# Adjacency product in float32r parts: row blocks taken in pairs, matmuls in turn into two PSUM banks, x loaded in smaller pieces

## The chip, the cores and the metric

One core of one Trainium2 chip. The metric is the device time of the whole kernel in microseconds. Before the change the median of three runs is 742.42 us (741.99 to 742.5).

## What is computed

x is 8192 x 128, adj is 8192 x 8192, both float32. Cut to what matters:

```python
agg = relu((adj @ x) @ W_agg)                 # W_agg is 128 x 128
s = sigmoid(w)[:, None]                       # one gate for each of 8192 rows
y = s * agg + (1.0 - s) * x
out = layernorm(x + y, axis=-1)               # over the 128 features, eps 1e-5
```

Nearly all work is in adj @ x. The 256 MB of adj are read from HBM once.

## The kernel before, in words

**Tiling.** adj's 8192 rows are cut into 16 blocks of 512 rows. For each block TensorE goes through 64 chunks of 128 nodes. A chunk's x tile (128 x 128) is the stationary operand, the chunk's piece of adj (128 nodes x 512 rows of the block, transposed on the host) is the moving one, and y_acc (features x 512 rows) accumulates in one PSUM bank over the whole block. Two banks of y_acc are used, one for even blocks and one for odd ones (`parity`).

**Three products.** Both operands are split into a high part that is rounded to float32r and a low part that is the rest. Each chunk takes three matmuls (L485 to L490): x_high with adj_high, x_high with adj_low, x_low with adj_high. So there are 16 x 64 x 3 = 3072 main matmuls of 512 columns, 192 in a block.

**Who makes the parts.** Four chunks form a group of 1 MB, loaded by one DMA of SyncE's queue into one of 8 slots (L156). ScalarE copies a group to adj_high (L210), VectorE subtracts to adj_low (L337), both into a ring of 4 groups. ScalarE may write a ring place when PE has used the group that was there (`group_used`, L226); PE waits for `low_ready` (L474); SyncE may load into a slot when VectorE has read it (`low_ready`, L154). A block is 16 groups of 12 matmuls. x is split in the same way, by L235 and L353, while block 0 is computed: its 4 MB come in 8 pieces of 8 chunks (512 KB) in the same queue, one ahead of each two groups (L178), through two staging slots. Rows of 2 KB make up such a transfer.

**What follows a block.** While block b is multiplied, the block before it is finished, at steps that are written out by hand (L52 to L60), each ahead of the group of that number: at group 4 ScalarE copies y_acc to y_t (L244) and PE multiplies it by W_agg in four tiles (L458, the second product, float32, into four banks of agg); at group 8 ScalarE applies relu and gate (L258); at 9 VectorE mixes in the residual (L364); at 10 come the statistics (L373 to L390); at 12 ScalarE's root (L263), at 13 VectorE's inversion (L399 to L414), at 14 ScalarE's normalization (L270), at 15 the store from ScalarE's queue (L277). The residual x_high + x_low of the next block is made by GpSimd (L517) into a single tile, as soon as the mix has read the one before. y_t, rows, stats and the small tiles exist once.

**Loops and ends.** PE writes out blocks 0 and 1 and then loops 7 times over two blocks (L497); ScalarE does alike and writes out the last two blocks. VectorE loops over single blocks (L439). In the last block the last four groups are split in two pieces, and the last load is in two pieces (L195). In the tail block 15 is finished: the copy and the second product in two halves, gates and mix tile by tile, normalization shared between ScalarE (two tiles) and VectorE (two, L449), the last store from SyncE (L201).

Of the kernel before, what the change touches and what calls it, by code (L numbers as in the profile page):

```python
# [5 lines left out]
F32 = mybir.dt.float32  # L6
# [16 lines left out]
GROUP_CHUNKS = 4  # L23
GROUP = GROUP_CHUNKS * BLOCK
# [3 lines left out]
EDGE = 2  # L28

LOAD_GROUPS = 1  # L30
LOAD_CHUNKS = LOAD_GROUPS * GROUP_CHUNKS
LOAD = LOAD_CHUNKS * BLOCK
LOADS = CHUNKS // LOAD_CHUNKS
SLOTS = 8
SLOT_ROUNDS = LOADS // SLOTS
assert BLOCKS % 2 == 0 and GROUPS % RING == 0 and LOADS % SLOTS == 0


X_CHUNKS = 8
X_PIECES = CHUNKS // X_CHUNKS  # L40
X_SLOTS = 2

X_FIRST = 2

X_GROUPS = X_CHUNKS // GROUP_CHUNKS
X_AHEAD_OF = X_GROUPS // LOAD_GROUPS

COPY_AT = RING  # L52
PRODUCT_AT = RING
GATE_AT = 2 * RING
MIX_AT = 2 * RING + 1
STATS_AT = 2 * RING + 2
ROOT_AT = 3 * RING
INVERT_AT = 3 * RING + 1
NORMALIZE_AT = 3 * RING + 2
STORE_AT = 3 * RING + 3  # L60

def build(nc, adj_loads, x_rows, gate_w, w_agg, out_rows):
    with ExitStack() as ctx:  # L65
# [10 lines left out]
        adj_raw = sbuf("adj_raw", [P, SLOTS, LOAD])  # L76
# [3 lines left out]
        x_stage = sbuf("x_stage", [P, X_SLOTS, X_CHUNKS, D])  # L80
# [9 lines left out]
        rows = sbuf("rows", [P, TILES, D])  # L90
# [17 lines left out]
        y_acc = psum("y_acc", [D, 2, BLOCK])  # L108
# [5 lines left out]
        last_piece_landed = semaphore("last_piece_landed")  # L114
# [3 lines left out]
        out_stored = semaphore("out_stored")  # L118
# [30 lines left out]
        @block.sync  # L149
        def _(sp):  # L150

            def free_slot(round_, slot):

                sp.wait_ge(low_ready, LOAD_CHUNKS * (SLOTS * (round_ - 1) + slot + 1))  # L154

            def load(round_, slot):  # L156
                sp.dma_start(adj_raw[:, slot, :], adj_loads[round_ * SLOTS + slot])\  # L157
                  .then_inc(adj_landed[slot], 16)

            def load_pieces(round_, slot, cut, first_landed):  # L160
                n = round_ * SLOTS + slot
                sp.dma_start(adj_raw[:, slot, 0:cut], adj_loads[n, :, 0:cut])\  # L162
                  .then_inc(first_landed, 16)
                sp.dma_start(adj_raw[:, slot, cut:LOAD], adj_loads[n, :, cut:LOAD])\  # L164
                  .then_inc(adj_landed[slot], 16)
# [11 lines left out]
            for n in range(LOADS):  # L177
                if n % X_AHEAD_OF == 0:  # L178
                    load_x(n // X_AHEAD_OF)
                if n == 0:  # L180
                    load_pieces(0, 0, EDGE * BLOCK, first_piece_landed)
                    continue
                if n >= SLOTS:
                    free_slot(n // SLOTS, n % SLOTS)
                load(n // SLOTS, n % SLOTS)
            end = BLOCKS * SLOT_ROUNDS - 1
            with sp.Fori(SLOT_ROUNDS, end) as r:
                for s in range(SLOTS):
                    free_slot(r, s)
                    load(r, s)  # L190
            for s in range(SLOTS - 1):
                free_slot(end, s)
                load(end, s)
            free_slot(end, SLOTS - 1)
            load_pieces(end, SLOTS - 1, LOAD - EDGE * BLOCK, last_piece_landed)  # L195

            sp.wait_ge(normed_ready, BLOCKS)
            sp.wait_ge(last_normed_ready, 1)  # L200
            sp.dma_start(out_rows[LAST], rows[:, :, :].rearrange("p t d -> p (t d)"))\  # L201
              .then_inc(out_stored, 16)

            sp.wait_ge(out_stored, 16 * BLOCKS)

        @block.scalar
        def _(act):
            def split_high(ring_slot, slot, part_of, first, end):
                raw = part_of * GROUP_CHUNKS
                nc.scalar.activation(adj_high[:, ring_slot, first * BLOCK:end * BLOCK],  # L210
                                     adj_raw[:, slot, (raw + first) * BLOCK:(raw + end) * BLOCK],
                                     ACT.Copy).then_inc(high_ready, end - first)

            def split_group(b, g, has_before, in_pieces=False, early=None,
                            ends_load=True):
                n, part_of = divmod(g, LOAD_GROUPS)
                round_ = b * SLOT_ROUNDS + n // SLOTS
                slot = n % SLOTS
                if early is not None:

                    act.wait_ge(early, 16)
                else:
                    act.wait_ge(adj_landed[slot], 16 * (round_ + 1))
                if has_before:

                    act.wait_ge(group_used, RING * (b * ROUNDS + g // RING - 1) + g % RING + 1)  # L226
                split_high(g % RING, slot, part_of, 0, EDGE if in_pieces else GROUP_CHUNKS)
                if in_pieces:
                    if early is not None and ends_load:
                        act.wait_ge(adj_landed[slot], 16 * (round_ + 1))  # L230
                    split_high(g % RING, slot, part_of, EDGE, GROUP_CHUNKS)

            def split_x_high(n, first=0, end=X_CHUNKS):
                act.wait_ge(x_landed[n % X_SLOTS], 16 * (n // X_SLOTS + 1))
                nc.scalar.activation(x_high[:, n * X_CHUNKS + first:n * X_CHUNKS + end, :],  # L235
                                     x_stage[:, n % X_SLOTS, first:end, :], ACT.Copy)\
                  .then_inc(x_high_ready, end - first)


            def copy_y(b, parity, first, end):  # L240


                act.wait_ge(group_used, GROUPS * (b + 1))
                nc.scalar.activation(y_t[:, first:end, :].rearrange("d t p -> d (t p)"),  # L244
                                     y_acc[:, parity, first * P:end * P], ACT.Copy)\
                  .then_inc(y_copied, end - first)


            def gate_agg(b, first_block, tile_by_tile=False):
                if not first_block:  # L250

                    act.wait_ge(out_stored, 16 * b)
                if not tile_by_tile:
                    act.wait_ge(agg_ready, TILES * (b + 1))
                for t in range(TILES):
                    if tile_by_tile:
                        act.wait_ge(agg_ready, TILES * b + t + 1)
                    nc.scalar.activation(rows[:, t, :], agg[:, t, 0:D], ACT.Relu,  # L258
# [8 lines left out]
            def normalize(b, tiles):  # L267
                act.wait_ge(rstd_ready, b + 1)
                for t in range(tiles):
                    last = nc.scalar.activation(rows[:, t, :], rows[:, t, :], ACT.Identity,  # L270
                                                scale=rstd[:, t:t + 1], bias=shift[:, t:t + 1])
                last.then_inc(normed_ready, 1)

            def store(b):

                act.wait_ge(normed_ready, b + 1)
                act.dma_start(out_rows[b], rows[:, :, :].rearrange("p t d -> p (t d)"))\  # L277
                   .then_inc(out_stored, 16)

            def stream_block(b, parity, first_block=False, last_block=False):
                for g in range(GROUPS):
                    if g == COPY_AT:
                        copy_y(b - 1, 1 - parity, 0, TILES)
                    if g == GATE_AT:
                        gate_agg(b - 1, first_block)
                    if g == ROOT_AT:
                        root(b - 1)
                    if g == NORMALIZE_AT:  # L290
                        normalize(b - 1, TILES)
                    if g == STORE_AT:
                        store(b - 1)
                    ends = last_block and g >= GROUPS - RING
                    last_load = last_block and g >= GROUPS - LOAD_GROUPS
                    split_group(b, g, True, in_pieces=ends,
                                early=last_piece_landed if last_load else None,
                                ends_load=g == GROUPS - 1)
# [3 lines left out]
            for g in range(GROUPS):  # L302
                if g % X_GROUPS == 0:
                    split_x_high(g // X_GROUPS, 0, X_FIRST if g == 0 else X_CHUNKS)
                if g == 1:
                    split_x_high(0, X_FIRST, X_CHUNKS)
                split_group(0, g, g >= RING, in_pieces=g == 0,
                            early=first_piece_landed if g == 0 else None)
# [237 lines left out]
```

## Time and profile before

| | |
|---|---|
| time, median of 3 runs | 742.42 us |
| time of the profiled execution | 742.09 us |
| its span, first to last instruction | 740.3 us |
| TensorE matmul busy | 97% of the span |
| TensorE weight load busy | 80% |
| VectorE busy | 87% |
| ScalarE busy | 75% |
| GpSimd busy | 7% |
| moved by DMA | 277.08 MB, mean 374 GB/s |
| main matmuls, weight loads for them | 3072, 3072 |

The 1.8 us between span and time lie around the profiled instructions. Matmuls are pipelined: a record of 0.39 us overlaps the next ones, so the pace is read from the starts and not from the busy time. In a timeline line the columns are start in us from the span's start, duration in us (of all records together where several are merged), engine, line, operation, output<-inputs, shape, count, and in brackets the idle time before it and what ended it.

### The profile page before, as it was taken

To read this page: it belongs to the slowest core of one execution; us is meant where nothing else is said; L and a number is where in the kernel's file an instruction comes from. 1 tells how busy PE (TensorE), PEld (TensorE's weight loads), DVE (VectorE), ACT (ScalarE), POOL (GpSimd) and SP (SyncE) were. 2 spreads that over 40 slices of the span, in tenths; PEclk is the share of its full clock that TensorE was granted. 3 is DMA by queue.
4 is the path that set the end of the run, shared out by engine and by line. 5 is a ranking of instruction groups with operands and counts; after the bars stand their busy time and mean duration, and the time that the engine had idled before them with its cause. 6 is when DMAs were issued, how large, how long until landed. Compare 5 with 4: busy or idle time off the path is not lost.

```text
span 740.3 us, 10346 instructions
## 1 busy us (share of the span) xinstructions
PE 716.6 (97%) x3200; PEld 591.7 (80%) x3200; DVE 646.7 (87%) x594; ACT 551.6 (75%) x433; POOL 50.6 (7%) x20
## 2 busy tenths in 40 slices
PE   4989999999999999999999999999999999999995
PEld 3767888888888888888888888888888888888884
DVE  5889998999989899898999989899898999889894
ACT  5877887776877777777776877777777776877772
POOL 0000100101010010100101010010100101010010
PEclk9999999999999999999999999999999999999998
DMA  8999999999999999999999999999999999999920
GB/s 349 414 417 421 421 422 421 421 422 379 381 407 352 415 371 383 374 380 424 341 407 359 380 418 358 406 373 386 371 369 425 363 389 371 387 404 363 407 107 14
DMA packets 41931, 277.08 MB, mean 374 GB/s; under 512 B 4672, under 2 KB 4800, under 8 KB 9408
## 3 DMA queue, kind: packets, MB, share of 16 engines
q1 hardware_dynamic: 39472, 272.91, 92.3%
q10 hardware_dynamic: 2448, 4.03, 1.4%
q8 instruction: 6, 0.10, 0.1%
q14 instruction: 5, 0.04, 0.0%
HBM read 272.73 MB, written 4.19 MB: 374 GB/s over the span
## 4 chain that ended last, share of the span: by engine, by line
PE 91%; DMA 5%; DVE 2%; ACT 1%; issue 1%; SPq 1%; ACTq 0%; DVEq 0%
PE y_acc L487 89%; DMA adj_raw<-adj_loads 5%; PE agg L458 2%; ACT adj_high L210 1%; DVE adj_low L337 1%; DVE x_low L353 0%; SPq L172 0%; SPq L157 0%; DVE rows L364 0%; DVE stats L373 0%; ACT rows L270 0%; SPq L162 0%; SPq L164 0%; ACT y_t L244 0%; ACTq L65 0%
## 5 line engine op out<-in xcount | busy, mean ns | idle before, releaser
L337 DVE TENSOR_TENSOR adj_low<-adj_raw,adj_high 128x2048 fp32r<-128x2048 f32 (+1 forms) x261 | 579.7, 2251 | 72.1 <-ACT adj_high L210 70.7
L210 ACT ACTIVATE adj_high<-adj_raw 128x2048 fp32r<-128x2048 f32 (+1 forms) x261 | 488.3, 1883 | 144.9 <-PE y_acc L487 131.4
L487 PE MATMUL y_acc<-adj_high,x_high 128*128 128x512 f32 x1024 | 401.7, 392 | 15.4 <-DVE adj_low L337 15.4
L487 PE MATMUL y_acc<-adj_low,x_high 128*128 128x512 f32 x1024 | 399.5, 390 | 0.0
L487 PE MATMUL y_acc<-adj_high,x_low 128*128 128x512 f32 x1024 | 399.5, 390 | 0.0
L487 PEld LDWEIGHTS y_acc<-adj_high,x_high 128*128 128x128 f32 x1024 | 192.8, 188 | 59.0 <-issue 17.1
L487 PEld LDWEIGHTS y_acc<-adj_high,x_low 128*128 128x128 f32 x1024 | 192.8, 188 | 40.2
L487 PEld LDWEIGHTS y_acc<-adj_low,x_high 128*128 128x128 f32 x1024 | 192.8, 188 | 39.4
L517 POOL TENSOR_TENSOR residual<-x_high,x_low 128x512 f32<-128x512 f32 x16 | 50.4, 3152 | 658.9 <-DVE rows L364 604.2
L270 ACT ACTIVATE rows<-rows,shift,rstd 128x128 f32<-128x128 f32 x62 | 25.7, 484 | 26.1 <-DVE shift L414 26.1
L364 DVE SCALAR_TENSOR_TENSOR rows<-residual,keep,rows 128x128 f32<-128x128 f32 x64 | 18.1, 346 | 7.0 <-ACT rows L258 7.0
L458 PEld LDWEIGHTS agg<-weights,y_t 128*128 128x128 f32 x128 | 16.7, 191 | 2.2 <-issue 1.0
L258 ACT ACTIVATE rows<-agg,gate 128x128 f32<-128x128 f32 x64 | 17.9, 362 | 0.4 <-PE agg L458 0.4
L458 PE MATMUL agg<-weights,y_t 128*128 128x128 f32 x128 | 16.9, 275 | 0.6 <-ACT y_t L244 0.6
L353 DVE TENSOR_TENSOR x_low<-x_stage,x_high 128x1024 fp32r<-128x1024 f32 (+2 forms) x9 | 9.9, 1101 | 6.2 <-ACT x_high L235 6.2
L244 ACT ACTIVATE y_t<-y_acc 128x512 f32<-128x512 f32 (+1 forms) x17 | 9.3, 553 | 7.3 <-PE y_acc L487 7.3
L373 DVE BATCH_NORM_STATS2 stats<-rows 128x6 f32<-128x128 f32 x64 | 13.8, 279 | 0.0
L235 ACT ACTIVATE x_high<-x_stage 128x1024 fp32r<-128x1024 f32 (+2 forms) x9 | 8.5, 949 | 0.0
L263 ACT ACTIVATE std<-variance,eps 128x4 f32<-128x4 f32 x16 | 4.5, 280 | 2.2 <-DVE variance L390 2.2
L381 DVE TENSOR_TENSOR mean_gap<-stats 128x4 f32<-128x4 f32 x16 | 5.6, 349 | 0.6
L235 ACT ACT_TABLE_LOAD x1 | 1.3, 1283 | 5.3 <-DMA x_stage<-x_rows 5.3
L408 DVE TENSOR_SCALAR factor<-product 128x4 f32<-128x4 f32 x16 | 2.7, 170 | 0.6
(20 smaller groups left out, 29.9 us busy)
## 6 DMA issues: line engine op xcount, KB each, us to landing
adj_raw<-adj_loads SPq DMA_DIRECT2D x254, 1024.0 KB, 7.4
x_stage<-x_rows SPq DMA_DIRECT2D x8, 512.0 KB, 8.4
out_rows<-rows ACTq DMA_DIRECT2D x15, 256.0 KB, 6.6
adj_raw<-adj_loads SPq DMA_DIRECT2D x4, 512.0 KB, 5.9
out_rows<-rows SPq DMA_DIRECT2D x1, 256.0 KB, 2.0
weights<-w_agg ACTq DMA_DIRECT2D x1, 64.0 KB, 4.8
gate_logits<-gate_w ACTq DMA_DIRECT2D x1, 32.0 KB, 3.6
```

The costliest lines, as they stand in the source:

```text
L210: nc.scalar.activation(adj_high[:, ring_slot, first * BLOCK:end * BLOCK], adj_raw[:, slot, (raw + first) * BLOCK:(raw + end) * BLOCK], ACT ...
L235: nc.scalar.activation(x_high[:, n * X_CHUNKS + first:n * X_CHUNKS + end, :], x_stage[:, n % X_SLOTS, first:end, :], ACT.Copy)\
L244: nc.scalar.activation(y_t[:, first:end, :].rearrange("d t p -> d (t p)"), y_acc[:, parity, first * P:end * P], ACT.Copy)\
L258: nc.scalar.activation(rows[:, t, :], agg[:, t, 0:D], ACT.Relu, scale=gate[:, b, t:t + 1]).then_inc(gated_ready, 1)
L270: last = nc.scalar.activation(rows[:, t, :], rows[:, t, :], ACT.Identity, scale=rstd[:, t:t + 1], bias=shift[:, t:t + 1])
L337: nc.vector.tensor_tensor(adj_low[:, g % RING, part], adj_raw[:, n % SLOTS, (raw + first) * BLOCK:(raw + end) * BLOCK], adj_high[:, g % RI ...
L353: nc.vector.tensor_tensor(x_low[:, part, :], x_stage[:, n % X_SLOTS, first:end, :], x_high[:, part, :].bitcast(F32), ALU.subtract)\
L364: last = nc.vector.scalar_tensor_tensor(rows[:, t, :], residual[:, t, :], keep[:, b, t:t + 1], rows[:, t, :], ALU.mult, ALU.add)
L373: last = nc.vector.bn_stats(stats[:, t, :], rows[:, t, :])
L458: nc.tensor.matmul(agg[:, t, 0:D], y_t[:, t, :], weights[:, :], start=True, stop=True).then_inc(agg_ready, 1)
L487: last = nc.tensor.matmul(y_acc[:, parity, :], x_part[:, chunk, :], adj_part[:, g % RING, part], start=(chunk == 0 and n == 0), stop=(chun ...
L517: nc.gpsimd.tensor_tensor(residual[:, :, :], x_high[:, tiles, :].bitcast(F32), x_low[:, tiles, :].bitcast(F32), ALU.add)\
```

## The change

Two blocks are now one stream. A group holds two chunks of two blocks (again 1 MB and 12 matmuls), the host lays adj out accordingly, and a stream has 32 groups. Each x tile is used for both blocks in a row, matmul by matmul: x_high with adj_high of the one and of the other block, then x_high with both adj_low, then x_low with both adj_high. y_acc has four banks: two for the pair in work, two for the pair before. The finishing steps of the pair's first block are at groups 4 to 15 of the next stream, those of the second at 18 to 29; the two blocks use different `rows` tiles (the second is x's first staging slot) and different semaphores for their stores. x comes in 16 pieces of 4 chunks (256 KB), through four staging slots; one still comes ahead of each two groups. PE and ScalarE write out streams 0 and 1 and loop three times over two streams, that is four blocks; VectorE loops over single streams. Nothing is split in pieces at the end, and in the tail both blocks of the last pair are finished. The diff, cut to its core:

```diff
-GROUP_CHUNKS = 4
-GROUP = GROUP_CHUNKS * BLOCK
+PAIR = 2
+STREAMS = BLOCKS // PAIR
+GROUP_CHUNKS = 2
+GROUP = GROUP_CHUNKS * PAIR * BLOCK
...
-X_CHUNKS = 8
-X_SLOTS = 2
-X_FIRST = 2
+X_SLOTS = 4
+X_GROUPS = TILES // GROUP_CHUNKS
...
+EARLY = Steps(copy=4, product=4, gate=8, mix=9, stats=10, root=12, invert=13, normalize=14, store=15)
+LATE = Steps(copy=18, product=18, gate=22, mix=23, stats=24, root=26, invert=27, normalize=28, store=29)
...
-        rows = sbuf("rows", [P, TILES, D])
+        rows = (sbuf("rows", [P, TILES, D]), x_stage[:, 0, :, :])
...
-        y_acc = psum("y_acc", [D, 2, BLOCK])
+        y_acc = psum("y_acc", [D, 2, PAIR, BLOCK])
...
             def load_x(n):
                 if n >= X_SLOTS:
-                    sp.wait_ge(x_low_ready, X_CHUNKS * (n - X_SLOTS + 1))
-                b0, b1 = n * X_CHUNKS // TILES, (n + 1) * X_CHUNKS // TILES
-                sp.dma_start(
-                    x_stage[:, n % X_SLOTS, :, :].rearrange("p (b t) d -> p b (t d)", t=TILES),
-                    x_rows[b0:b1].rearrange("b p n -> p b n"))\
+                    sp.wait_ge(x_low_ready, TILES * (n - X_SLOTS + 1))
+                sp.dma_start(x_stage[:, n % X_SLOTS, :, :].rearrange("p t d -> p (t d)"), x_rows[n])\
                   .then_inc(x_landed[n % X_SLOTS], 16)
...
# ScalarE, the tail
-            copy_y(LAST, 1, 0, TILES // 2)
-            copy_y(LAST, 1, TILES // 2, TILES)
-            gate_agg(LAST, False, tile_by_tile=True)
+            copy_y(STREAMS, 0, 1)
+            gate_agg(LAST - 1, 0)
+            copy_y(STREAMS, 1, 1)
+            gate_agg(LAST, 1)
+            root(LAST - 1)
+            normalize(LAST - 1, 0, TILES)
+            store(LAST - 1, 0)
             root(LAST)
-            normalize(LAST, TILES // 2)
+            normalize(LAST, 1, TILES // 2)
...
# VectorE, the tail
-            mix(LAST, tile_by_tile=True)
-            moments(LAST)
-            invert(LAST)
+            for side, b in enumerate((LAST - 1, LAST)):
+                mix(b, side)
+                moments(b, side)
+                invert(b)
...
# TensorE
+            def multiply(s, g, half, first_group=False):
+                for c in range(GROUP_CHUNKS):
+                    chunk = g * GROUP_CHUNKS + c
+                    if first_group:
+                        pe.wait_ge(low_ready, c + 1)
+                    elif c == 0:
+                        pe.wait_ge(low_ready, CHUNKS * s + chunk + GROUP_CHUNKS)
                     for n, (x_part, adj_part) in enumerate(
                             ((x_high, adj_high), (x_high, adj_low), (x_low, adj_high))):
-                        last = nc.tensor.matmul(y_acc[:, parity, :], x_part[:, chunk, :],
-                                                adj_part[:, g % RING, part],
-                                                start=(chunk == 0 and n == 0),
-                                                stop=(chunk == CHUNKS - 1 and n == 2))
-                    if c == GROUP_CHUNKS - 1:
-                        last.then_inc(group_used, 1)
+                        for side in range(PAIR):
+                            at = (c * PAIR + side) * BLOCK
+                            last = nc.tensor.matmul(y_acc[:, half, side, :], x_part[:, chunk, :],
+                                                    adj_part[:, g % RING, at:at + BLOCK],
+                                                    start=(chunk == 0 and n == 0),
+                                                    stop=(chunk == CHUNKS - 1 and n == 2))
+                last.then_inc(group_used, 1)
...
-            with pe.Fori(1, BLOCKS // 2) as pair:
-                stream_block(2 * pair, 0, 2)
-                stream_block(2 * pair + 1, 1, 2)
+            with pe.Fori(1, STREAMS // 2) as q:
+                pe.wait_ge(y_copied, TILES * PAIR * (2 * q - 1))
+                stream(2 * q, 0)
+                pe.wait_ge(y_copied, TILES * PAIR * 2 * q)
+                stream(2 * q + 1, 1)
```

## Rows read from the trace of the kernel before

**Rows 1.** The page, part 1: busy time, share of the span, instructions.

```profile
PE 716.6 (97%) x3200; PEld 591.7 (80%) x3200; DVE 646.7 (87%) x594; ACT 551.6 (75%) x433; POOL 50.6 (7%) x20
```

**Rows 2.** The page, part 5: weight loads for the second product of each chunk.

```profile
L487 PEld LDWEIGHTS y_acc<-adj_low,x_high 128*128 128x128 f32 x1024 | 192.8, 188 | 39.4
```

**Rows 3.** The timeline of PE around the start of block 6.

```profile
286.24 0.39 PE L487 MATMUL y_acc<-adj_high,x_low 128*128 128x512 f32 x1
286.47 0.39 PE L487 MATMUL y_acc<-adj_high,x_high 128*128 128x512 f32 x1
286.70 0.39 PE L487 MATMUL y_acc<-adj_low,x_high 128*128 128x512 f32 x1
```

**Rows 4.** The timeline of PE around the second product in block 6.

```profile
297.35 1.05 PE L458 MATMUL agg<-weights,y_t 128*128 128x128 f32 x8
298.16 0.48 PE L487 MATMUL y_acc<-adj_high,x_high 128*128 128x512 f32 x1
298.47 0.40 PE L487 MATMUL y_acc<-adj_low,x_high 128*128 128x512 f32 x1
```

**Rows 5.** The timeline of PE in the first group.

```profile
10.42 0.63 PE L487 MATMUL y_acc<-adj_high,x_low 128*128 128x512 f32 x1
10.85 0.63 PE L487 MATMUL y_acc<-adj_high,x_high 128*128 128x512 f32 x1
```

**Rows 6.** The timeline of ScalarE in block 0: groups 2, 8, 9, 10, 14.

```profile
14.36 1.92 ACT L210 ACTIVATE adj_high<-adj_raw 128x2048 fp32r<-128x2048 f32 x1 [0.96 <-DMA adj_raw<-adj_loads]
...
33.32 1.92 ACT L210 ACTIVATE adj_high<-adj_raw 128x2048 fp32r<-128x2048 f32 x1 [0.97 <-issue]
35.81 1.92 ACT L210 ACTIVATE adj_high<-adj_raw 128x2048 fp32r<-128x2048 f32 x1 [0.57 <-DMA adj_raw<-adj_loads]
...
39.65 1.92 ACT L210 ACTIVATE adj_high<-adj_raw 128x2048 fp32r<-128x2048 f32 x1 [0.97 <-issue]
...
53.49 1.92 ACT L210 ACTIVATE adj_high<-adj_raw 128x2048 fp32r<-128x2048 f32 x1 [0.97 <-issue]
```

**Rows 7.** The timeline of PE: first matmuls of groups 8 and 14 and of block 1.

```profile
37.78 0.47 PE L487 MATMUL y_acc<-adj_high,x_high 128*128 128x512 f32 x1 [0.24 <-DVE adj_low L337]
...
58.78 0.47 PE L487 MATMUL y_acc<-adj_high,x_high 128*128 128x512 f32 x1 [1.43 <-DVE adj_low L337]
...
64.34 0.39 PE L487 MATMUL y_acc<-adj_high,x_high 128*128 128x512 f32 x1
```

**Rows 8.** The timeline of GpSimd and of VectorE (groups 14 and 15).

```profile
55.19 1.29 POOL L517 TENSOR_TENSOR residual<-x_high,x_low 128x512 f32<-128x512 f32 x1 [54.74 <-DVE x_low L353]
```

```profile
55.52 5.32 DVE L337 TENSOR_TENSOR adj_low<-adj_raw,adj_high 128x2048 fp32r<-128x2048 f32 x2 [0.41 <-ACT adj_high L210]
```

**Rows 9.** DMA queues: instruction queue of 38:44 us, then all queues of 190:690 us.

```profile
q8 instruction: 1, 0.02, 1.1%
```

```profile
q1 hardware_dynamic: 25914, 188.75, 95.6%
q10 hardware_dynamic: 1669, 3.03, 1.6%
```

**Rows 10.** The timeline of all engines in the tail, and a normalization of block 14.

```profile
730.51 0.39 PE L487 MATMUL y_acc<-adj_high,x_low 128*128 128x512 f32 x1
730.99 0.66 ACT L244 ACTIVATE y_t<-y_acc 128x256 f32<-128x256 f32 x2 [7.30 <-PE y_acc L487]
...
731.52 1.13 PE L458 MATMUL agg<-weights,y_t 128*128 128x128 f32 x8 [0.62 <-ACT y_t L244]
732.08 1.14 ACT L258 ACTIVATE rows<-agg,gate 128x128 f32<-128x128 f32 x4 [0.43 <-PE agg L458]
732.56 1.14 DVE L364 SCALAR_TENSOR_TENSOR rows<-residual,keep,rows 128x128 f32<-128x128 f32 x4 [6.97 <-ACT rows L258]
...
735.38 0.30 ACT L263 ACTIVATE std<-variance,eps 128x4 f32<-128x4 f32 x1 [2.16 <-DVE variance L390]
...
736.79 0.16 DVE L414 SCALAR_TENSOR_TENSOR shift<-mean_sum,rstd 128x4 f32<-128x4 f32 x1
```

```profile
718.25 1.65 ACT L270 ACTIVATE rows<-rows,shift,rstd 128x128 f32<-128x128 f32 x4 [1.54 <-DVE shift L414]
```

More of the change, by code:

```diff
@@ L27, with build @@
 ROUNDS = GROUPS // RING
[L28 to L33, printed above, removed]
-SLOTS = 8
-SLOT_ROUNDS = LOADS // SLOTS
-assert BLOCKS % 2 == 0 and GROUPS % RING == 0 and LOADS % SLOTS == 0
-X_CHUNKS = 8
-X_PIECES = CHUNKS // X_CHUNKS
-X_SLOTS = 2
-X_FIRST = 2
[L45 to L64, printed above, removed]
+SLOTS = 8
+SLOT_ROUNDS = GROUPS // SLOTS
+assert GROUPS % RING == 0 and GROUPS % SLOTS == 0
+X_SLOTS = 4
+X_GROUPS = TILES // GROUP_CHUNKS
+Steps = namedtuple("Steps", "copy product gate mix stats root invert normalize store")
+EARLY = Steps(copy=4, product=4, gate=8, mix=9, stats=10, root=12, invert=13, normalize=14, store=15)
+LATE = Steps(copy=18, product=18, gate=22, mix=23, stats=24, root=26, invert=27, normalize=28, store=29)
+def build(nc, adj_groups, x_rows, gate_w, w_agg, out_rows):
     with ExitStack() as ctx:
@@ L186, in _ @@
-            end = BLOCKS * SLOT_ROUNDS - 1
-            with sp.Fori(SLOT_ROUNDS, end) as r:
+                    sp.wait_ge(x_low_ready, TILES * (n - X_SLOTS + 1))
+                sp.dma_start(x_stage[:, n % X_SLOTS, :, :].rearrange("p t d -> p (t d)"), x_rows[n])\
+                  .then_inc(x_landed[n % X_SLOTS], 16)
+            for g in range(GROUPS):
+                if g % X_GROUPS == 0:
+                    load_x(g // X_GROUPS)
+                if g == 0:
+                    load_first()
+                    continue
+                if g >= SLOTS:
+                    free_slot(g // SLOTS, g % SLOTS)
+                load(g // SLOTS, g % SLOTS)
@@ L190, in _ @@
                     load(r, s)
[L191 to L195, printed above, removed]
             sp.wait_ge(normed_ready, BLOCKS)
             sp.wait_ge(last_normed_ready, 1)
-            sp.dma_start(out_rows[LAST], rows[:, :, :].rearrange("p t d -> p (t d)"))\
-              .then_inc(out_stored, 16)
-            sp.wait_ge(out_stored, 16 * BLOCKS)
+            sp.dma_start(out_rows[LAST], rows[LAST % 2].rearrange("p t d -> p (t d)"))\
+              .then_inc(out_stored[LAST % 2], 16)
@@ L206, in _, with split_high @@
+            for parity in (0, 1):
+                sp.wait_ge(out_stored[parity], 16 * BLOCKS // 2)
         @block.scalar
         def _(act):
[L208 to L211, printed above, removed]
+            def split_high(ring_slot, slot, first, end):
+                part = slice(first * PAIR * BLOCK, end * PAIR * BLOCK)
+                nc.scalar.activation(adj_high[:, ring_slot, part], adj_raw[:, slot, part],
@@ L283, in stream_block, with stream @@
+            def stream(s, half, first_pair=False):
                 for g in range(GROUPS):
[L284 to L298, printed above, removed]
+                    for side, at in enumerate((EARLY, LATE)):
+                        b = PAIR * (s - 1) + side
+                        if g == at.copy:
+                            copy_y(s, side, 1 - half)
+                        if g == at.gate:
+                            gate_agg(b, side, has_stored=not first_pair)
+                        if g == at.root:
+                            root(b)
+                        if g == at.normalize:
+                            normalize(b, side, TILES)
+                        if g == at.store:
+                            store(b, side)
@@ L438, in _ @@
             dve.wait_ge(keep_ready, 1)
[L439 to L445 removed]
+            with dve.Fori(1, STREAMS) as s:
+                stream(s)
+            for side, b in enumerate((LAST - 1, LAST)):
+                mix(b, side)
+                moments(b, side)
+                invert(b)
             dve.wait_ge(rstd_ready, BLOCKS)
             for t in range(TILES // 2, TILES):
[L449 to L450 removed]
+                last = nc.vector.tensor_scalar(rows[1][:, t, :], rows[1][:, t, :],
+                                               rstd[:, t:t + 1], shift[:, t:t + 1],
+                                               ALU.mult, ALU.add)
             last.then_inc(last_normed_ready, 1)
@@ new lines, in multiply, with stream @@
+                last.then_inc(group_used, 1)
+            def stream(s, half, first_pair=False):
+                for g in range(GROUPS):
+                    for side, at in enumerate((EARLY, LATE)):
+                        if g == at.product:
+                            end_block(PAIR * (s - 1) + side, side == 1 or not first_pair)
+                    multiply(s, g, half)
+            for g in range(GROUPS):
+                if g % X_GROUPS == 0:
+                    pe.wait_ge(x_low_ready, GROUP_CHUNKS * g + TILES)
+                multiply(0, g, 0, first_group=g == 0)
```

229 lines of the change are left out of this document (93 added, 136 removed).

## The prediction

> **What bounds the kernel now.** I read the page first: TensorE is busy for 97% of the span, more than any other engine [rows 1]. Busy time says little about pipelined matmuls, so the next view is the timeline of PE, read by starts. Around 286 us they are 0.227 us apart, and 0.227 us again across 286.47 [rows 3]. That row is the first matmul of a block: the second product at 297.35 [rows 4] stands behind 4 groups of 12 matmuls, 48 x 0.2267 = 10.88 us earlier. There the bank changes and the accumulation restarts, and nothing changes in the spacing. So a block costs 192 x 0.2267 = 43.53 us, plus its second product: 297.35 to 298.16 is 0.81 us, and the next step is 0.31 instead of 0.23 [rows 4], so 0.90 us in all.
>
> From 64.34 us on [rows 7] this adds up without a gap: 64.34 + 15 x (43.53 + 0.90) - 0.23 = 730.56, against 730.51 for the last main matmul [rows 10]. So between block 1 and the end PE alone sets the time. Left are the front (block 0 ends at 64.34, though its 192 matmuls are 43.5 us of work) and the tail (740.3 - 730.51 = 9.79 us).
>
> The front waits for data. ScalarE starts the high parts of an even group at 33.32 and 39.65, of the odd one between at 35.81 [rows 6]. So 1 MB takes 2.49 us, and a pair of groups with its 0.5 MB piece of x takes 6.33 us, 1.35 of them for x. PE wants a pair every 24 x 0.2267 = 5.44 us and loses 0.89 us in each. From ScalarE's start of an even group to PE's first matmul on it are 37.78 - 33.32 = 4.46 us [rows 6, 7].
>
> **The change, part by part.**
> 1. *x tile used twice in a row, two banks in turn.* The number of matmuls stays 3072, and their shapes stay. The old order already runs two matmuls in a row on the same x_high tile (high and low part of adj), and the trace has 1024 weight loads for the second of them [rows 2], with the same 0.227 us between starts [rows 3]. So reuse neither removes a load nor shortens a step; the bank change at 286.47 doesn't either. Cost and gain: 0. The bound upwards is also the row at the block boundary, one changed bank at no extra time. The bound downwards stands under the rivals.
> 2. *x in 256 KB pieces, one for each two groups, as before one of 512 KB for each two.* Per matmul x is now loaded half as fast: a pair of groups takes 2 x 2.49 + 0.67 = 5.65 us, still more than PE's 5.44. By half pieces, group 2 can be split at 14.36 - 2 x 0.675 = 13.01 [rows 6], and group 2k (of 32) starts on PE at 13.01 + 4.46 + 5.65 x (k - 1), for k = 15 at 96.6. PE's own pace would bring it there near 93.5, so the data decide. I check the same sum on the kernel before: 14.36 + 6 x 6.33 + 4.46 = 56.8 for group 14, but PE starts it at 58.78 [rows 7]. Of the missing 2.0 us, 1.2 is a late landing: ScalarE starts that group at 53.49, not at 52.34 [rows 6]; in that stretch the instruction queue loads 16 KB [rows 9]. The other 0.83 us is GpSimd's first residual at 55.19, beside which two subtractions of 2.29 us take 5.32 with what lies between [rows 8]. I keep both: 96.6 + 1.2 + 0.83 = 98.6, plus two groups and a restart, 5.52, gives 104.1 for the end of the first two blocks. Before it is 64.34 + 43.53 = 107.9. Gain: 3.75 us. Bounds: without the late landing 4.9; with three of them instead of one 1.4 (the stretch that waits for data and passes through written-out code is now two blocks long).
> 3. *Start.* The first x piece is half as long (-0.67 us) and its first copy larger (+0.2). As PE waits for data behind it, this is inside part 2 and worth nothing by itself. The table load and gate of group 4 are in the same place in both.
> 4. *Middle.* 14 blocks of matmuls and 14 second products lie behind block 1 before; 14 blocks and 14 products after, the product of block 14 being moved from the last stream to the tail, and that of block 0 from before that point to behind it. So one product less lies ahead of the last main matmul: -0.90. ScalarE, VectorE and the second products do the same work per 16 groups at steps 4 to 15 and 18 to 29; copies still wait for work that is over. The stores alternate between two tiles, which only loosens a wait. What covers them all is that PE has no gap.
> 5. *Last group in pieces dropped.* The last groups have long landed; PE shows no gap there: 0.
> 6. *Tail.* Two blocks finish in it instead of one, through one y_t and one residual. From the last main matmul's start, in us by [rows 10]: copy at 0.48 for 0.6 (two halves take 0.66), product at 1.2, all four tiles at 2.4 (1.13 for eight records and an issue), gates to 3.55 (1.14). ScalarE then copies block 15 to 4.1, its product runs 4.2 to 5.35, gates to 6.55. VectorE mixes block 14 from 3.6; mix to root is 735.38 - 732.56 = 2.82, so 6.4, but root 14 stands behind the gates of 15: 6.55. Root to shift is 1.57: 8.1. Mix 15 stands behind that on VectorE: 8.15 + 2.82 + 1.57 = 12.55, and from shift's end (736.95) to the end are 3.35: 15.9 us, against 9.79. Normalizing and storing block 14 (1.65 for four tiles, then an issue) ends near 10.3 on ScalarE, before root 15 is wanted at 11.0. GpSimd's residual of block 15 waits for mix 14 (4.75) and then takes 1.3 us alone, so it hides behind invert 14. Cost: +6.1 us. Bounds: 5 if copies and gates overlap better, 7.5 if little does.
>
> Sum: -3.75 - 0.90 + 6.1 = +1.45 us. The profiled span becomes 741.75, its own time 742.09 + 1.45 = 743.5. The median of the runs is 0.33 above that of the profiled one, so 742.42 + 1.45 = 743.9.
>
> **Rivals.**
> *A faster step on PE.* For: at 10.42 and 10.85 the step is 0.427 us [rows 5], what 512 columns take at 1.2 GHz, while at 2.4 GHz it is 0.2267 and not 0.2133. Something adds 13 ns only at the full clock, and writing one bank again and again might be it. Against: rows 2 and 3. If the pairing removed all of it, 3072 x 13.3 ns = 41 us would go: about 703; if half, 723. The Trainium skill (TensorE: Matmul & The Clock Gate, on the time between back-to-back matmuls) gives 215.7 ns for 512 columns at the full clock; by it the kernel would come to an estimated 710. The trace differs from it here, with 226.7 ns. Chance 0.06.
> *A longer tail.* Its place is between mix 14 and mix 15. GpSimd's residual took 1.29 us at 55.19, but a VectorE instruction beside it became 0.83 longer [rows 8]; here that would be the moments of block 14, which feed root 14 and all behind it. If residual 15 takes over 3.4 us it also ends later than 8.15 and holds mix 15 itself. That is the point from which it decides. Price 0.8, with a second late landing in the front 2.0: 744.7 to 745.9, slower. Chance 0.14.
> *Code loaded again in the loop.* The loop bodies of PE and ScalarE hold four blocks instead of two. Before, no instruction queue appears between 190 and 690 us [rows 9], so the body stays loaded. If the doubled one doesn't, there are two returns, each with at most a load of code exposed: nothing where queued matmuls cover it, 6 us (about two groups and a bit of PE's work) where they don't. At 3 us for each of the two returns: about 749.9. The Trainium skill (Runtime: NRT & Kernel Launch) gives PE's instruction RAM as 128 KiB, or 2048 instructions; the new body is 4 x 200 matmuls with as many loads, 1600, plus waits, which would just fit. No row here shows that limit. Chance 0.05.
> *Smaller pieces of x don't land sooner* (a cost for each transfer, not for each byte): then the pair stays at 6.33 us for 15 pairs, up to 10 us more, 754. Against: the pieces keep their row length. This is the case in which the change doesn't do what it says. Chance 0.04.
> *A better front and tail*: no late landing (-1.2) and a tail of 5 instead of 6.1: 741.6, or a little under. For: only one such landing was seen. Chance 0.11.
>
> **How the numbers follow.** 0.2% (about 1.5 us, what a measurement of this kernel can tell from no change) lies at 740.9 and 743.9. The forecast, 0.60, is at the upper edge: 0.33 within, 0.27 above. Slower also are the tail, the code and the pieces (0.14 + 0.05 + 0.04), 0.50 in all. The better front splits 0.05 within and 0.06 below, and the faster step adds 0.06 below: 0.38 and 0.12. The range goes from the good end (no late landing, short tail, a bit of luck: 740.8) to three late landings with the longer tail (743.9 + 2.4 + 0.8, and a little for the middle: 747.8); it leaves out the faster step, the reload and the uncut pieces, 0.15.
>
> **What would show it.** Right: steps of 0.227 us on PE whether the bank or x tile changes or not; 3072 weight loads; the third block's first matmul near 104; last main matmul near 725.9; 15.9 us behind it, with mix 15 directly behind shift 14. Wrong: steps under 0.22 (first rival), gaps on PE at the loop's returns with instruction loads behind 200 us, even groups of the first stream split every 6.3 us, or residual 15 as what releases mix 15.

## The result and the profile after

The changed kernel takes 745.07 us (median of 7 runs, 744.78 to 745.53) against 742.39 for the kernel before in the same rounds: 1.0036 times as long, 95% interval 1.0027 to 1.0045. It is 2.7 us slower. The profiled execution took 745.09 us, its span 742.5.

The page of the kernel after, parts 1, 3 and 5: busy time, the instruction queues, and the weight loads for x_high with the low part of adj.

```profile
PE 717.9 (97%) x3200; PEld 592.2 (80%) x3200; DVE 647.8 (87%) x597; ACT 552.2 (74%) x435; POOL 48.6 (7%) x20
...
q8 instruction: 12, 0.20, 0.1%
q14 instruction: 7, 0.06, 0.0%
...
L439 PEld LDWEIGHTS y_acc<-adj_low,x_high 128*128 128x128 f32 x1024 | 192.8, 188 | 40.4
```

Nothing has moved against [rows 1, 2]: as many weight loads, of the same length. Each x tile is loaded again for the second block. The timeline of PE in the middle shows the pace; the records are merged in pairs here, since two neighbours now have the same name.

```profile
286.01 0.61 PE L439 MATMUL y_acc<-adj_high,x_high 128*128 128x512 f32 x2
286.46 0.62 PE L439 MATMUL y_acc<-adj_low,x_high 128*128 128x512 f32 x2
```

Two matmuls take 286.46 - 286.01 = 0.45 us; over the twelve that start from 723.02 on, up to the one at 725.74, it is 2.72 / 12 = 0.2267 us each. That is the step of [rows 3], though every matmul goes to the other bank. The middle is as it was. The front and the tail are not. In the front, ScalarE's starts on groups 2, 8, 10, 12, 22 and 30:

```profile
13.29 1.91 ACT L183 ACTIVATE adj_high<-adj_raw 128x2048 fp32r<-128x2048 f32 x1 [0.72 <-DMA adj_raw<-adj_groups]
...
30.25 1.92 ACT L183 ACTIVATE adj_high<-adj_raw 128x2048 fp32r<-128x2048 f32 x1 [0.73 <-issue]
...
35.88 1.92 ACT L183 ACTIVATE adj_high<-adj_raw 128x2048 fp32r<-128x2048 f32 x1 [0.71 <-issue]
...
42.22 1.92 ACT L183 ACTIVATE adj_high<-adj_raw 128x2048 fp32r<-128x2048 f32 x1 [1.40 <-issue]
...
70.63 1.92 ACT L183 ACTIVATE adj_high<-adj_raw 128x2048 fp32r<-128x2048 f32 x1 [0.88 <-issue]
...
93.27 1.92 ACT L183 ACTIVATE adj_high<-adj_raw 128x2048 fp32r<-128x2048 f32 x1 [0.71 <-issue]
```

A pair of groups takes 35.88 - 30.25 = 5.63 us (6.33 in [rows 6]), and the late landing is back, 0.7 us in size: 42.22 instead of 41.5. At the end of the first stream PE waits once more, for group 30, and the second stream starts at 104.22 (timeline of PE; then of VectorE and GpSimd at the same place):

```profile
97.16 0.61 PE L439 MATMUL y_acc<-adj_high,x_low 128*128 128x512 f32 x2
98.70 0.70 PE L439 MATMUL y_acc<-adj_high,x_high 128*128 128x512 f32 x2 [0.93 <-DVE adj_low L298]
...
104.22 0.62 PE L439 MATMUL y_acc<-adj_high,x_high 128*128 128x512 f32 x2
```

```profile
95.29 3.27 DVE L298 TENSOR_TENSOR adj_low<-adj_raw,adj_high 128x2048 fp32r<-128x2048 f32 x1 [0.26 <-ACT adj_high L183]
```

```profile
95.11 1.29 POOL L479 TENSOR_TENSOR residual<-x_high,x_low 128x512 f32<-128x512 f32 x1 [94.67 <-DVE x_low L305]
```

Without the second product, the kernel before was at that point at 64.34 + 43.53 = 107.87 us [rows 7]. The front has gained 3.65 us. From 104.22 on PE has no gap; 14 blocks at 43.53 and 14 products at 0.90 lead to the last main matmul, whose start is 104.22 + 622.0 - 0.23 = 726.0. The tail, timeline of all engines:

```profile
725.74 0.61 PE L439 MATMUL y_acc<-adj_high,x_low 128*128 128x512 f32 x2
726.46 0.60 ACT L210 ACTIVATE y_t<-y_acc 128x512 f32<-128x512 f32 x1 [8.96 <-PE y_acc L439]
...
727.11 1.16 PE L415 MATMUL agg<-weights,y_t 128*128 128x128 f32 x8 [0.75 <-ACT y_t L210]
728.36 1.14 ACT L223 ACTIVATE rows<-agg,gate 128x128 f32<-128x128 f32 x4 [1.31 <-PE agg L415]
729.38 0.61 ACT L210 ACTIVATE y_t<-y_acc 128x512 f32<-128x512 f32 x1
...
730.04 2.08 PE L415 MATMUL agg<-weights,y_t 128*128 128x128 f32 x8 [1.78 <-ACT y_t L210]
...
732.22 1.14 ACT L223 ACTIVATE x_stage<-agg,gate 128x128 f32<-128x128 f32 x4 [2.23 <-PE agg L415]
...
733.23 0.31 ACT L228 ACTIVATE std<-variance,eps 128x4 f32<-128x4 f32 x1
...
734.74 1.14 DVE L316 SCALAR_TENSOR_TENSOR x_stage<-residual,keep,x_stage 128x128 f32<-128x128 f32 x4
...
737.56 0.30 ACT L228 ACTIVATE std<-variance,eps 128x4 f32<-128x4 f32 x1 [1.06 <-DVE variance L342]
...
740.06 0.35 SPq L173 DMA_DIRECT2D out_rows<-x_stage  x1
```

The last main matmul starts at 725.74 + 0.23 = 725.97, the span ends at 742.54: 16.57 us, against 9.79 before [rows 10]. One row stands out: the same eight records of a second product take 1.16 us at 727.11 and 2.08 at 730.04. The granted clock differs too (windows, PE alone; the columns are stretch, length, busy time, granted clock, DMA share, GB/s):

```profile
728.40:730.10 1.70, 0.06 (x1) 0.85 0.00 0
730.10:731.10 1.00, 1.00 (x5) 0.50 0.00 0
```

PE had nothing to do between the end of block 14's product (728.3) and 730.04, the clock went to 0.50 (the 1.2 GHz level) meanwhile, and the second product ran at that. Experiments 1 and 2 test whether the clock is the cause.

So the profiled span says: front -3.65, one product fewer ahead of the last matmul -0.90, tail +6.78, in all +2.24 us (740.30 to 742.54).

### The profile page after: what moved, and what is told of

Its sections match the earlier page's. It is cut to its first block, busy times and chain, and to the rows that moved or that the text cites. A ratio compares the mean times of both kernels' runs of the same rounds, so it can differ in the third digit from the quotient of the medians.

```text
span 742.5 us, 10056 instructions
## 1 busy us (share of the span) xinstructions
PE 717.9 (97%) x3200; PEld 592.2 (80%) x3200; DVE 647.8 (87%) x597; ACT 552.2 (74%) x435; POOL 48.6 (7%) x20
## 4 chain that ended last, share of the span: by engine, by line
PE 85%; DMA 9%; DVE 2%; ACT 2%; issue 1%; SPq 1%; ACTq 0%; DVEq 0%
PE y_acc L439 83%; DMA adj_raw<-adj_groups 9%; PE agg L415 2%; DVE adj_low L298 1%; ACT adj_high L183 1%; SPq L140 0%; SPq L154 0%; DVE x_stage L316 0%; ACT x_stage L223 0%; ACT y_t L210 0%; ACT rows L223 0%; DVE stats L325 0%; ACT std L228 0%; ACT x_stage L235 0%; SPq L145 0%
## 5 line engine op out<-in xcount | busy, mean ns | idle before, releaser
L439 PE MATMUL y_acc<-adj_high,x_high 128*128 128x512 f32 x1024 | 318.9, 393 | 11.7 <-DVE adj_low L298 11.6
L439 PE MATMUL y_acc<-adj_low,x_high 128*128 128x512 f32 x1024 | 316.2, 390 | 0.0
L439 PE MATMUL y_acc<-adj_high,x_low 128*128 128x512 f32 x1024 | 315.7, 390 | 0.0
L235 ACT ACTIVATE rows<-rows,shift,rstd 128x128 f32<-128x128 f32 x32 | 13.2, 483 | 12.9 <-DVE shift L366 12.9
L235 ACT ACTIVATE x_stage<-x_stage,shift,rstd 128x128 f32<-128x128 f32 x30 | 12.4, 484 | 12.9 <-DVE shift L366 12.9
L316 DVE SCALAR_TENSOR_TENSOR rows<-residual,keep,rows 128x128 f32<-128x128 f32 x32 | 9.1, 345 | 8.9 <-ACT rows L223 8.9
L210 ACT ACTIVATE y_t<-y_acc 128x512 f32<-128x512 f32 x16 | 9.3, 578 | 9.0 <-PE y_acc L439 9.0
L305 DVE TENSOR_TENSOR x_low<-x_stage,x_high 128x512 fp32r<-128x512 f32 x16 | 10.9, 684 | 5.0 <-ACT x_high L203 5.0
L203 ACT ACTIVATE x_high<-x_stage 128x512 fp32r<-128x512 f32 x16 | 9.8, 614 | 0.0
L316 DVE SCALAR_TENSOR_TENSOR x_stage<-residual,keep,x_stage 128x128 f32<-128x128 f32 x32 | 9.1, 346 | 0.0
```

The costliest lines, as they stand in the source:

```text
L203: nc.scalar.activation(x_high[:, part, :], x_stage[:, n % X_SLOTS, :, :], ACT.Copy)\
L210: nc.scalar.activation(y_t[:, :, :].rearrange("d t p -> d (t p)"), y_acc[:, half, side, :], ACT.Copy)\
L235: last = nc.scalar.activation(rows[parity][:, t, :], rows[parity][:, t, :], ACT.Identity, scale=rstd[:, t:t + 1], bias=shift[:, t:t + 1])
L305: nc.vector.tensor_tensor(x_low[:, part, :], x_stage[:, n % X_SLOTS, :, :], x_high[:, part, :].bitcast(F32), ALU.subtract)\
L316: last = nc.vector.scalar_tensor_tensor(rows[parity][:, t, :], residual[:, t, :], keep[:, b, t:t + 1], rows[parity][:, t, :], ALU.mult, AL ...
L439: last = nc.tensor.matmul(y_acc[:, half, side, :], x_part[:, chunk, :], adj_part[:, g % RING, at:at + BLOCK], start=(chunk == 0 and n == 0 ...
```

## The experiments

The ratios are to the kernel before, in the same rounds, with 95% intervals. Its median was 742.19 in the first four, 742.23 in the next four, 742.32 for the last.

**1. Another order of the six matmuls (order_by_block).**

```diff
-                    for n, (x_part, adj_part) in enumerate(
-                            ((x_high, adj_high), (x_high, adj_low), (x_low, adj_high))):
-                        for side in range(PAIR):
+                    for side in range(PAIR):
+                        for n, (x_part, adj_part) in enumerate(
+                                ((x_high, adj_high), (x_high, adj_low), (x_low, adj_high))):
```

> The changed kernel with the six matmuls of a chunk in another order: the three of the one block, then the three of the other. Two matmuls in a row on one x tile now occur once in three steps instead of every second step, and the bank changes once in three matmuls instead of each time. My theory (a matmul's step of 0.2267 us depends on neither): 745.1 us within 0.7, steps of 0.226 to 0.227 us, first stream over at 104.2. Rival (reuse or the bank change does shorten or lengthen a step, and something else gives it back): 1 ns in a step would be 3 us, so the time moves by 1.5 us or more.

Measured: 744.56 us, 1.0036 (1.0022 to 1.0049). The timeline of PE in the middle, and at the start of the second stream:

```profile
286.11 0.39 PE L439 MATMUL y_acc<-adj_high,x_high 128*128 128x512 f32 x1
286.34 0.39 PE L439 MATMUL y_acc<-adj_low,x_high 128*128 128x512 f32 x1
286.57 0.39 PE L439 MATMUL y_acc<-adj_high,x_low 128*128 128x512 f32 x1
...
104.33 0.39 PE L439 MATMUL y_acc<-adj_high,x_high 128*128 128x512 f32 x1
```

The step is the same 0.227 us. The order by which the change is named is worth nothing either way; the ratio is that of the changed kernel. Only the profiled execution has a shorter tail, 16.01 us. Its product of block 15 starts at 730.14, after the same 1.78 us of idle time, but with the clock still up and in 1.16 us, by the timeline and the windows:

```profile
730.14 1.16 PE L415 MATMUL agg<-weights,y_t 128*128 128x128 f32 x8 [1.78 <-ACT y_t L210]
```

```profile
730.10:731.10 1.00, 0.96 (x8) 1.00 0.08 16
```

So the length of that product varies with the clock from one execution to the next. Of the four traces of kernels with this tail and no filler, two have 2.1 us, one 1.16, and one (experiment 5) 1.58, with the clock at 1.00 until 729.6 us, in the middle of the product, and at 0.50 from 730.0 on.

**2. Matmuls that fill the wait of the tail (tail_filler).** They write a bank whose content is no longer read, so the output stays the same.

```diff
             end_block(LAST - 1, True)
+            for _ in range(8):
+                nc.tensor.matmul(y_acc[:, 0, 0, :], x_high[:, 0, :], adj_high[:, 0, 0:BLOCK],
+                                 start=True, stop=True)
             end_block(LAST, True)
```

> The changed kernel with eight matmuls of 512 columns between the two second products of the tail, on data that is there, into a bank that is free (1.8 us of work, in a wait of 1.8 us). My theory (the second product of the tail took 2.08 us instead of 1.16 because the granted clock had fallen to one half at 729.6, after TensorE had had nothing since 728.3): the clock stays up, the product takes about 1.16 us, the tail 15.7 instead of 16.6, the kernel 744.1. Rival (it is slow because of what it waits for or reads, y_t fresh from ScalarE): 2.1 us as before, 745.1 or a little more for the filler.

Measured: 744.14 us, 1.0028 (1.0018 to 1.0038). Its tail in the timeline:

```profile
727.59 2.07 PE L468 MATMUL y_acc<-adj_high,x_high 128*128 128x512 f32 x8
...
729.61 1.16 PE L415 MATMUL agg<-weights,y_t 128*128 128x128 f32 x8
...
730.40 1.26 POOL L482 TENSOR_TENSOR residual<-x_high,x_low 128x512 f32<-128x512 f32 x1 [31.02 <-DVE rows L316]
...
731.26 0.42 DVE L333 TENSOR_TENSOR mean_gap<-stats 128x4 f32<-128x4 f32 x1
...
732.26 0.30 ACT L228 ACTIVATE std<-variance,eps 128x4 f32<-128x4 f32 x1 [0.25 <-DVE variance L342]
```

The product takes 1.16 us behind a y_t that ended just before it (728.94 + 0.62 = 729.56), as in experiment 1: it was the clock, not the fresh y_t. That the filler is what kept the clock up, one trace can't show, since experiment 1 had it up without one. The nine runs point that way: their mean granted clock is 0.994 to 0.996, against 0.991 to 0.993 in the seven of the changed kernel. The product is 0.92 us shorter but the tail only 0.56 (16.01 us), because now root 14 waits for something else, the variance of block 14. That is late by 0.25 us, with GpSimd's residual beside it: VectorE's small subtraction at 731.26 takes 0.42 us, and 0.17 in the kernel before and in this kernel's block 15, where GpSimd is idle. So the 744.14 that meet the expected 744.1 are in part luck: of the trace's gain 0.56 us is tail and 0.43 is an earlier last main matmul (725.54), which lies ahead of the filler. The ratio's interval overlaps that of the changed kernel.

**3. x in the first half of the first stream (x_early).** Loads and both splits of x, one piece ahead of each of 16 groups.

```diff
-                if g % X_GROUPS == 0:
-                    load_x(g // X_GROUPS)
+                if g < BLOCKS:
+                    load_x(g)
```

> The changed kernel with a 256 KB piece of x ahead of each of the first 16 groups instead of each second of 32. My theory (the front gained because x is spread over twice as many matmuls, so that a pair of groups takes 5.65 us to land instead of 6.33): pairs of groups are split every 6.3 us through group 15, then PE is never short again; the second half of the stream is 43.5 us of pure work, its end near 107.9 instead of 104.2, the kernel 748.8. Rival (the front gained by the smaller pieces or the deeper staging): the end of the first stream stays near 104, the kernel at 745.

Measured: 748.23 us, 1.0079 (1.0065 to 1.0092). ScalarE's starts on groups 8 and 10, and the second stream's start on PE:

```profile
29.62 1.92 ACT L183 ACTIVATE adj_high<-adj_raw 128x2048 fp32r<-128x2048 f32 x1 [0.75 <-issue]
...
35.91 1.92 ACT L183 ACTIVATE adj_high<-adj_raw 128x2048 fp32r<-128x2048 f32 x1 [0.72 <-issue]
```

```profile
107.45 0.62 PE L439 MATMUL y_acc<-adj_high,x_high 128*128 128x512 f32 x2
```

A pair takes 6.29 us, and 3.2 us of the front's gain are gone. The gain comes from spreading x over twice as much matmul work.

**4. Small pieces of x alone (x_small_before).** In the kernel before: X_CHUNKS 8 to 4, X_SLOTS 2 to 4, X_FIRST 2 to 4, and the two lines that split the rest of the first piece go.

> The kernel before with x in 16 pieces of 256 KB through four slots, one ahead of each group (and the first piece whole). My theory (small pieces by themselves gain nothing while the same bytes land per matmul): block 0 ends within 0.7 us of 64.3, the kernel within 0.7 of 742.4. Rival (small pieces and deeper staging are what shortened the front): block 0 ends 2 to 4 us earlier, the kernel at 739 to 740.

Measured: 741.91 us, 0.9998 (0.9989 to 1.0007), no measurable difference. Block 0 ends at 63.66 instead of 64.34, at the edge of what was expected. Small pieces without the pairing are nearly nothing.

**5, 6. GpSimd's first residual later (pool_late, before_pool_late).** The same line in the changed kernel and in the one before, with each one's own constants.

```diff
                     pool.wait_ge(x_low_ready, CHUNKS)
+                    pool.wait_ge(low_ready, CHUNKS + 6 * GROUP_CHUNKS)
```

> The changed kernel with GpSimd's first residual started only after group 6 of the second stream, instead of at once when x is split. My theory (beside it VectorE's subtraction of group 30 takes 0.83 us longer, at the one place where PE waits for just that): the step into group 31 near 97.4 us loses its stall of about 1 us, all behind it moves up by 0.8, the kernel 744.2 (from 745.1). Rival (the data of that group land late anyway): nothing moves, 745.1.

> The kernel before with GpSimd's first residual started only after group 6 of block 1. My theory: group 14 starts on PE 0.8 us earlier than 58.78, block 0 ends at 63.5, the kernel 741.6. Rival (that stall is the late landing alone): 742.4.

Measured: 743.82 us, 1.0023 (1.0014 to 1.0032), and 741.25 us, 0.9986 (0.9977 to 0.9995). First the changed kernel: the place where the stall was, on PE, and the subtraction of group 30 on VectorE.

```profile
97.73 0.70 PE L439 MATMUL y_acc<-adj_high,x_high 128*128 128x512 f32 x2
```

```profile
95.29 2.29 DVE L298 TENSOR_TENSOR adj_low<-adj_raw,adj_high 128x2048 fp32r<-128x2048 f32 x1 [0.27 <-ACT adj_high L183]
```

Then PE in the kernel before:

```profile
57.96 0.47 PE L487 MATMUL y_acc<-adj_high,x_high 128*128 128x512 f32 x1 [0.64 <-DVE adj_low L337]
```

The subtraction starts at the same time and takes 2.29 us instead of 3.27. 98.70 has become 97.73, and 58.78 [rows 7] 57.96. One instruction of 1.3 us on an engine that is busy 7% of the time cost each kernel 0.8 to 1 us, since it made VectorE late where PE waited for just that.

**7, 8. Only the first two blocks as a pair (front_pair, front_pair_late).** Made from the kernel before. The shortened diff; the steps that finish blocks 0 and 1 beside block 2 are as the expectation says.

```diff
+            def stream_pair():
+                for chunk in range(CHUNKS):
+                    g, c = divmod(chunk, GROUP_CHUNKS // PAIR)
...
+                        for side in range(PAIR):
+                            at = (c * PAIR + side) * BLOCK
+                            last = nc.tensor.matmul(y_acc[:, 2 - side, :], x_part[:, chunk, :],
+                                                    adj_part[:, g % RING, at:at + BLOCK],
...
-            stream_block(0, 0, 0)
+            stream_pair()
             pe.wait_ge(weights_landed, 16)
-            stream_block(1, 1, 1)
-            with pe.Fori(1, BLOCKS // 2) as pair:
+            stream_block(2, 0, 1, first=True)
+            stream_block(3, 1, 2)
+            with pe.Fori(2, BLOCKS // 2) as pair:
```

> The kernel before, in which only blocks 0 and 1 are taken as a pair (x in 16 small pieces over both), the other 14 one by one; blocks 0 and 1 are both finished beside block 2 and the start of block 3; the tail is that of before. My theory (the pair pays only in the front, by 3.6 us, and costs only in the tail): first pair over at 104.2, 14 blocks at 43.53 and 15 products at 0.9, last main matmul near 726.9, tail 9.8, span 736.7 and the kernel 738.7, 0.5% under before. Rival (something of what the change lost lies in the middle or comes back in block 2, where VectorE now has two blocks to finish): gaps on PE in 104 to 150 us, the kernel at 740 to 742.

> The kernel of front_pair with GpSimd's first residual started only after group 6 of block 2. If pool_late's theory holds, 0.8 us less than front_pair: 737.9. If it doesn't, the same as front_pair.

Measured: 739.75 us, 0.9965 (0.9953 to 0.9977), and 739.53 us, 0.9963 (0.995 to 0.9977). Both beat both kernels; the pair does pay in the front alone. But they are 1 and 1.6 us short of what I expected, and the residual's 0.8 us do not show in the time of the second. The timelines have the reason: front_pair on PE, front_pair_late on PE, then front_pair on ScalarE.

```profile
104.13 0.39 PE L545 MATMUL y_acc<-adj_high,x_high 128*128 128x512 f32 x1
...
157.41 0.39 PE L545 MATMUL y_acc<-adj_high,x_low 128*128 128x512 f32 x1
158.61 0.50 PE L545 MATMUL y_acc<-adj_high,x_high 128*128 128x512 f32 x1 [0.81 <-DVE adj_low L360]
```

```profile
103.06 0.43 PE L545 MATMUL y_acc<-adj_high,x_high 128*128 128x512 f32 x1
...
146.49 0.50 PE L545 MATMUL y_acc<-adj_high,x_high 128*128 128x512 f32 x1 [0.60 <-DVE adj_low L360]
```

```profile
152.08 1.65 ACT L271 ACTIVATE x_stage<-x_stage,shift,rstd 128x128 f32<-128x128 f32 x4 [3.14 <-DVE shift L437]
```

The pair is over at 104.13 as planned, and a stall of 1 us comes in block 3. In front_pair_late the pair is over 1.07 us earlier, so the later residual did pay; but a second stall of 0.8 us at 146.49 stands beside that of block 3, and the gain is lost again. ScalarE sat for 3.1 us before block 1's normalization, waiting for VectorE's shift, and the group behind it was late. That was my own order of the steps: ScalarE runs ahead, and I had put what it waits for only one group ahead of it.

**9. The same with the steps spread (front_pair_spread).**

```diff
-                    if late and g == 1:
+                    if late and g == 2:
                         root(1)
-                    if late and g == 3:
+                    if late and g == 6:
                         normalize(1, 1, TILES)
+                    if late and g == 7:
                         store(1, 1)
...
-                    if late and g == 2:
+                    if late and g == 0:
+                        moments(1, 1)
+                    if late and g == 4:
                         invert(1)
```

> The kernel of front_pair_late with the finishing steps of block 1 spread wider: statistics at group 0 of block 3, root at 2, inversion at 4, normalization at 6, store at 7 (they were at 15 of block 2, then 1, 2, 3 and 3). In front_pair_late PE has two gaps, 0.76 us at 145.5 and 1.03 us at 157.3, and ScalarE sits 3.9 us waiting for VectorE's inversion at 152. My theory (those gaps are that wait, since a normalization one group behind the inversion blocks ScalarE, which runs ahead of VectorE): both gaps go, PE has no gap from 103 us on, last main matmul near 726.1, the kernel 737.8. Rival (the gaps come from DMA, which is still short of data there and carries two stores): the gap at 157 stays and the kernel is within 0.5 of 739.5.

Measured: 737.83 us, 0.9944 (0.993 to 0.9957). ScalarE's normalization and PE at the place of the old stall:

```profile
156.45 1.65 ACT L271 ACTIVATE x_stage<-x_stage,shift,rstd 128x128 f32<-128x128 f32 x4
```

```profile
157.47 0.39 PE L546 MATMUL y_acc<-adj_high,x_low 128*128 128x512 f32 x1
157.70 0.39 PE L546 MATMUL y_acc<-adj_high,x_high 128*128 128x512 f32 x1
```

The wait and the stall are gone. This is the best version: 4.5 us under the kernel before in the same rounds, and some 7 us under the changed one, which ran in others. Its tail is 9.85 us.

## Why the prediction was right, and where not

The forecast was 743.9 us, at the upper edge of no change, with slower as the likelier side; 745.07 is inside the range and slower by more than the bound of 0.2%. Point by point:

- **Reuse and banks, 0.** Shown, by the steps after and by experiment 1. The rival of a faster step is out. The Trainium skill (TensorE: Matmul & The Clock Gate, on the time between back-to-back matmuls) gives 215.7 ns for 512 columns; the traces here differ from it, with 226.7. What the extra 11 to 13 ns are is open.
- **Front, -3.75.** Measured -3.65; pair period 5.63 for 5.65, end of the first stream 104.22 for 104.1. Experiments 3 and 4 show that the spreading is the cause. That the end is met to 0.1 us is in part luck. The late landing came once, but it was 0.7 us and not the assumed 1.2; group 2 was split 0.3 us later than assumed (13.29 for 13.01), and the later pairs together took 0.2 us more. Several landings as late as the assumed one didn't occur. What makes the landing late is open. In every trace 16 KB of instructions are loaded a few us before it (at 38 to 39 us in the changed kernel, at 41 to 42 in the one before). But the changed kernel loads as much once more at 67 to 68 us, and the start behind that, 70.63, is late by 0.16 us only; so such a load does not by itself cost 0.7 us.
- **GpSimd's residual in the front, 0.83.** Shown by experiments 5 and 6, 0.97 us in the changed kernel and 0.82 in the one before.
- **Middle, -0.90, and no gaps.** Right. The rival of code loaded again is out: the page lists 12 + 7 loads instead of 6 + 5, but from 345 us to the end of the span no instruction queue appears, and PE has no gap.
- **Tail, +6.1.** This is the term that was mis-sized: it measured +6.78. The order of the chain was right, with mix 15 directly behind shift 14. What failed is the duration of block 15's product: I took 1.15 us, by the one product in the tail of before (1.13 in [rows 10]). But between the two products of the new tail PE is idle for 1.8 us, and the clock fell. It took 2.08 (experiments 1 and 2). The two kernels in which the clock stayed up have a tail of 16.01, 0.1 above my 15.9. The rival of a longer tail was right in its mechanism, GpSimd beside VectorE, but it is 0.25 us and not 0.8, and in the changed kernel it is hidden behind the late gates.
- **What lies around the span.** The sum kept it at 1.8 us. In the seven runs of the changed kernel it was 2.13 to 2.99, median 2.18 (2.59 in the profiled one). In the 50 runs of the kernel before beside the experiments it was 1.74 to 1.86. These are the 0.4 us by which the difference of the medians, 2.68, exceeds the 2.24 in the span. All kernels made from the changed one have at least 2.12; the front pairs of experiments 7 to 9, with the loops and the tail of before, mostly have 1.8. So it goes with the longer loops or the tail of two blocks; which, and why, was not tried and stays open.

So the mechanism held in front, middle and tail, and two sizes were off, 0.7 us in the tail and 0.4 outside the span, both upwards. That made a clear loss of what I had put at the edge of no change.

## What to carry to other kernels

A regrouping that pays at the start can cost more at the end: price both ends by themselves, and apply the change only where it pays. Here that is two blocks of sixteen. When a chain of small products is laid out for the tail, look for idle stretches of TensorE in it; the last products may run at half the clock. And give an engine that runs ahead several groups between its request and its wait.

## What the runs showed of the hardware

- The granted clock went down at 729.6 us in the changed kernel, 1.3 us after the end of a second product; in experiment 1 it was still up at 731.1, behind the same idle times and work. In the same place one execution gets full and another half speed, which is 0.56 us of tail.
- GpSimd and VectorE hinder each other by the kind of instruction. Beside the residual, VectorE's subtraction of 2048 columns became 0.83 us longer in the kernel before and 0.98 in the changed one, and the small one took 0.42 instead of 0.17; the statistics of a block (four instructions with one input each) took 0.87 us beside it and without it. The Trainium skill (SBUF — State Buffer, Who interferes with whom) says that a VectorE instruction with two inputs from SBUF contends with a GpSimd instruction that reads it; the trace agrees.
- Loop bodies of four blocks on TensorE, 1600 matmuls and weight loads, ran their later passes without another load of code: in the changed kernel none is in the queues from 345 us to the end of the span. The Trainium skill (Runtime: NRT & Kernel Launch, Instruction fetch mechanics) gives 2048 instructions for this engine's instruction RAM; the trace agrees, though no run here went over it.
